# A Macaron block on one core: the second feed-forward's sixteen shared down products all ahead of the dispatched tiles

### What is the reference?

```python
def ffn(xf):                                      # xf: 2048 x 256, normalised
    scores = sigmoid(xf @ gate_w.T)               # 2048 x 8
    topk_w, topk_idx = top_k(scores, 2)
    topk_w = topk_w / (topk_w.sum(-1, keepdims=True) + 1e-20) * 2.5
    shared_out = silu(xf @ shared_wg.T) * (xf @ shared_wu.T) @ shared_wd.T   # 352 wide
    h = silu(einsum('td,efd->etf', xf, exp_wg)) * einsum('td,efd->etf', xf, exp_wu)  # 176 wide
    all_out = einsum('etf,edf->etd', h, exp_wd)
    picked = all_out[topk_idx, arange(T)[:, None]]
    return shared_out + (topk_w[..., None] * picked).sum(axis=1)

x = x + 0.5 * ffn(layernorm(x))
x = x + attention(layernorm(x))
x = x + 0.5 * ffn(layernorm(x))
```

### What does the change do?

In the second feed-forward the six down products that stood behind the dispatched tiles stand ahead of them, after the other ten. All engines' loops take the number from the same constant. The branch `if n < NT`, with its wait for the last dispatched tile, is no longer entered.

```diff
-DOWNS_FIRST = [NT, 10]
+DOWNS_FIRST = [NT, NT]
```

### What does the profiler show before the change?

How to read it: one execution, slowest core, us unless ns; L and a number is a source line. 1 busy time by engine, 2 the same in 40 slices (tenths; PEclk the granted TensorE clock), 3 DMA queues, 4 the chain that set the end, 5 groups by cost and what they waited for, 6 DMA issues and landing times.

```text
span 826.8 us, 17066 instructions
## 1 busy us (share of the span) xinstructions
PE 684.9 (83%) x4582; PEld 599.7 (73%) x4582; DVE 565.0 (68%) x1737; ACT 460.8 (56%) x1466; POOL 354.8 (43%) x456
## 2 busy tenths in 40 slices
PE   4696879999478788898988889798898987599991
PEld 3586869988367667677777678677776976499981
DVE  5877747785457886777767766676664567377766
ACT  4772236665236656675756767666665551266650
POOL 1654615554023434443424534343441156255556
PEclk9897979999779999999999999999999999699996
DMA  9415539641502100000000000000001424244428
GB/s 328 151 69 207 194 92 270 182 126 65 185 1 77 40 1 2 1 2 1 0 0 0 0 0 0 0 0 0 2 1 38 173 88 149 85 131 133 125 88 291
DMA packets 39094, 68.13 MB, mean 82 GB/s; under 512 B 9792, under 2 KB 27680, under 8 KB 37216
## 3 DMA queue, kind: packets, MB, share of 16 engines
q1 hardware_dynamic: 32208, 48.15, 18.5%
q0 software_dynamic: 6816, 19.15, 6.2%
HBM read 41.85 MB, written 28.63 MB: 85 GB/s over the span
## 4 chain that ended last, share of the span: by engine, by line
PE 32%; issue 30%; POOL 17%; DVE 9%; ACT 5%; DMA 4%; SPq 1%; POOLq 0%; DVEq 0%; ACTq 0%
PE B L435 8%; POOL prob L1818 7%; PE B L437 6%; PE B L436 6%; POOL xs_d L1743 5%; POOL qsb L1812 3%; PE B L672 2%; DVE nmax L1600 1%; PE B L792 1%; DMA small<-in_small 1%; DVE B L1599 1%; PE B L715 1%; ACT prob L1090 1%; PE B L697 1%; PE B L714 1%
## 5 line engine op out<-in xcount | busy, mean ns | idle before, releaser
L1818 POOL TENSOR_TENSOR prob<-prob,rcp 128x512 f32<-128x512 f32 x96 | 99.0, 1045 | 179.0 <-DVE rcp L1605 179.0
L1090 ACT ACTIVATE prob<-B,nmax 128x128 f32<-128x128 f32 (+1 forms) x256 | 104.8, 430 | 56.0 <-DVE nmax L1600 56.0
L1775 POOL DMA_INDIRECT yt_d<-yb,dest x78 | 77.4, 992 | 87.7 <-ACT yb L1022 77.4
L1743 POOL DMA_INDIRECT xs_d<-xn,slot x64 | 64.5, 1008 | 67.4 <-DVE slot L1320 38.0
L1600 DVE TENSOR_REDUCE nmax<-B 128x2 f32<-128x512 f32 (+1 forms) x96 | 66.4, 692 | 3.3
L792 PE MATMUL B<-ident,qsb 128*128 128x128 f32 x256 | 39.5, 277 | 32.3 <-POOL qsb L1812 32.3
L1599 DVE TENSOR_TENSOR B<-B,mask 128x256 f32<-128x256 f32 (+1 forms) x96 | 49.3, 514 | 22.2 <-PE B L808 22.2
L435 PE MATMUL B<-gs_h,xh 128*128 128x352 f32 (+1 forms) x128 | 47.0, 367 | 20.0 <-DVE xl L1188 16.5
L435 PE MATMUL B<-we_h,rxh 128*128 x156 | 59.9, 384 | 3.1 <-DVE rxl L1188 1.4
L792 PEld LDWEIGHTS B<-ident,qsb 128*128 128x128 f32 x256 | 28.6, 142 | 46.1 <-issue 46.0
L1188 DVE TENSOR_TENSOR rxl<-B,rxh 128x256 fp32r<-128x256 f32 x78 | 33.1, 425 | 37.0 <-ACT rxh L1002 36.6
(11 more groups left out here) (235 smaller groups left out, 2398.9 us busy)
## 6 DMA issues: line engine op xcount, KB each, us to landing
xs<-xs_d SPq DMA_DIRECT2D x78, 136.0 KB
yg<-yt_d SPq DMA_DIRECT2D x16, 256.0 KB, 4.3
we_raw<-in_we SPq DMA_DIRECT2D x4, 704.0 KB, 10.9
xs_d<-in_padrows SPq DMA_DIRECT2D x16, 136.0 KB
keep_d<-web SPq DMA_DIRECT2D x2, 1024.0 KB, 9.4
wo_raw<-in_wo SPq DMA_DIRECT2D x2, 1024.0 KB, 8.8
yg_kv<-yt_d SPq DMA_DIRECT2D x8, 256.0 KB, 2.9
web<-keep_d SPq DMA_DIRECT2D x2, 1024.0 KB, 10.9
```

Source lines behind the costliest of these rows:

```text
L1090: last = fn(prob[:, u, i * w:(i + 1) * w], B[u][:, i * w:(i + 1) * w], ACT.Exp, bias=nmax[:, u, i:i + 1], accum_out=rsum[:, u, i:i + 1])
L1743: G.indirect_dma_start(out=xs_d[:, :], out_offset=bass.IndirectOffsetOnAxis(slot[:, t, j:j + 1], 0), in_=xn[:, t, :], in_offset=None).then ...
L1775: G.indirect_dma_start(out=yt_d[:, :], out_offset=bass.IndirectOffsetOnAxis(dest[:, s % 4:s % 4 + 1], 0), in_=yb[:, s % NY, :], in_offset= ...
L1818: G.tensor_tensor(place, place, rcp[:, u, 0:nh].unsqueeze(2).broadcast_to([P, nh, 512 // nh]), ALU.mult).then_inc(g_n, 1)
```

### How long did it take before?

| | before |
|---|---|
| median of 3 runs | 828.7 us |
| profiled execution, device time | 828.61 us |
| its span in the trace | 826.8 us |
| TensorE busy | 684.9 us (83%) |
| VectorE busy | 565.0 us (68%) |
| ScalarE busy | 460.8 us (56%) |
| GpSimd busy | 354.8 us (43%) |
| DMA, mean over the span | 82 GB/s |

### Did it help?

About level: a run takes 0.35% less time than it did.

With all sixteen down products ahead, the kernel takes 826.82 us (median of 12 runs, 824.93 to 829.96), beside 829.68 us for the kernel before in the same comparisons (12 runs, 827.82 to 833.05). The ratio is 0.9965, with a 95% interval of 0.9948 to 0.9981: 2.9 us faster, 0.35%.

What follows compares the result with a forecast made beforehand. Bound taken: dispatch ahead of the tiles; behind them TensorE's six down products, then the result's loads, additions and stores. 828.7 - 1.8 (end) - 1.0 (clock) = 825.9 us, range 823.2 to 828.4.

Steps and rivals of the forecast that it cites:

- The six products would fit into the idle time ahead of the first tile: Ahead of the dispatched tiles: six down products add about 8.5 us from 699.5, ending near 708, inside 12.33 us of idle time.
- The strongest way to a longer time: Ahead of the tiles: low-clock products take 2.3 us or more, overrun 1.5 or more; 830.5 us; chance of slower 0.05.
- the first tile's load comes no later for them: Ahead of the dispatched tiles: the load that ends TensorE's idle time at 711.81 us is not delayed by the six products.
- The gain at the end: Behind the tiles: VectorE begins combining some 2.4 us earlier, SyncE's loads and stores with it; counted as 1.8 us.
- The gain from the clock: At the first tiles: with about 4 us idle, TensorE's clock returns earlier; 1.0 us counted of a possible 2.

### Why the time was right, and its parts were not

**The main cause.** The kernel became 2.9 us faster (ratio 0.9965), in the main because VectorE is free when the first result rows come back at the end. Six down products behind the dispatched tiles held VectorE, which has to add each of them to x, until 810.4 us; only then came its first combination (the addition of a tile's loaded result rows to x), 8.99 us behind the issue of the last result scatter. There is room on chip for the rows of eight tiles, so SyncE's ninth load waited for that combination, the second half of the result loads went out late, and GpSimd, which combines every second tile, ran dry. Without the products the first combination comes 5.19 us behind the scatter, as soon as its rows have landed, and the end from that scatter on takes 22.69 us in place of 25.37. With VectorE alone held back again, by instructions that do nothing for the result, and TensorE and ScalarE idle, the end took 25.47 us and the kernel 830.43 us, beside 829.31 for the kernel before. With three products left behind the tiles, which VectorE finishes before the rows land, the end stayed short, 23.07 us.

**The six products would fit into the idle time ahead of the first tile.** Right. TensorE had stood still there for 12.33 us; the products followed one another every 1.41 us, the last addition began at 707.71, and 4.69 us of idle time were left. The strongest way to a longer time, a low clock that stretches a product to 2.3 us and makes six overrun (830.5 us; 828.7 and the 1.5 us of overrun give 830.2), did not come about: the granted clock was 1.00 while the six ran. That the first tile's load comes no later for them is not shown. It waits for GpSimd's scatters and came 0.58 us later in the changed kernel's trace; a pause of GpSimd between two scatters was 3.05 us in the kernel before and 3.29 to 4.44 us in the five kernels with more products ahead, one trace of each.

**The gain at the end, forecast at 1.8 us.** The mechanism was right, its size too small: 2.68 us between the two traces, and 2.0 to 2.7 us if two more traces with the same end (23.29 and 23.40 us) are counted. The forecast took GpSimd's first addition (808.11) for the time at which rows are there, saw that VectorE could begin about 2.4 us before its 810.42 (2.3 by these rows) and took a part off, because more transfers and additions would overlap. VectorE began 3.8 us earlier, counted from the last scatter (8.99 - 5.19): rows for it had landed even before GpSimd's first ones (806.90 and 807.66 in the changed kernel). The transfers did overlap more, and the DMA engines took it. Windows of the changed kernel (length, busy us of PE, PEld, DVE, ACT and POOL, granted clock, DMA share, GB/s):

```profile
808.30:812.30 4.00, 0.00 (x0) 0.00 (x0) 2.18 (x5) 0.00 (x0) 2.80 (x5) 0.50 0.99 345
812.30:816.30 4.00, 0.00 (x0) 0.00 (x0) 3.89 (x5) 0.00 (x0) 3.77 (x6) 0.50 1.06 393
816.30:820.30 4.00, 0.00 (x0) 0.00 (x0) 3.07 (x6) 0.00 (x0) 3.84 (x5) 0.50 1.07 393
```

The kernel before moved 316, 218 and 361 GB/s in the three stretches of 4 us from 808 to 820 us; here it is 345, 393 and 393, and GpSimd adds without a pause. The additions did get in each other's way: one of VectorE's takes 0.42 us alone and up to 0.94 beside GpSimd's. The Trainium skill, "SBUF — State Buffer", section "SBUF: two separate sides", says that VectorE and GpSimd share one pair of SBUF ports, and that a VectorE operation with two inputs in SBUF and a GpSimd operation that reads SBUF exclude each other for a whole instruction. The doubled length agrees that they hold each other up, but not for their whole recorded lengths: in the 12.06 us of GpSimd's last 14 additions VectorE made 12, and at the 0.76 and 0.42 us that they take alone, one behind the other, these would need 15.7 us (an estimate from these rows). GpSimd's 14 took 0.86 us each and it is now the last to finish; what the overlap costs the kernel was not measured.

**The gain from the clock, forecast at 1.0 us.** The direction was right, the size too large by a factor of three: 0.30 us between the two traces. The forecast said that TensorE's clock would come back earlier when the idle time ahead of the first tile falls from 12.33 to about 4 us. The idle time fell to 4.69 us, yet the clock still went to its lower level. It came back at about 717.7 us, beside 718.2, or 5.4 us behind the first tile's start, beside 6.4, and the tiles, from the first load to the last result scatter, took 91.58 us, beside 91.88. In all four traces with more than ten products ahead in which the clock fell, the tiles took 91.44 to 91.61 us. Filling the idle time with twenty-six useless transposes did not hold the clock either (91.44 us): it fell in the thin work of the first tiles themselves, between their loads. Only forty transposes, which ran 1.2 us past the landing of the first rows, held it, and the tiles then took 90.81 us. So holding the clock was worth about 0.8 us in that one trace, and up to 2 us, as an estimate, if the overrun is added back; no run shows that sum.

**What the forecast did not have.** The dispatch ahead of the tiles came 0.58 us later in the changed kernel's trace, for a pause in GpSimd's scatters that is told below. This is not shown to be an effect of the change: the first tile's load came between 709.55 and 712.60 us in the six traces, and between 710.13 and 712.60 us in the four with all sixteen products ahead. The gain forecast was 2.8 us, the median gain 2.9. That a term too small at the end and one too large at the tiles made up for each other is luck: a time that is met does not confirm its parts.

### What carries over to other kernels?

Work that an engine may do anywhere belongs into the wait that nobody can shorten, not ahead of the first instruction that starts a chain of transfers. What such work costs at the end is not its length but how much later the engine comes to that first instruction: with three of these products there the end took 23.07 us, no more than in some traces with none (22.69 to 23.40), and with six 25.37 us. And before a gain from the clock is counted on, look at how thin the work behind the gap is, since the clock can fall in that as well as in the gap.

### What did the runs show of the hardware?

GpSimd's 32 row scatters follow one another every 1.27 us, apart from a wait for VectorE's slots behind the tenth, but pause behind the 14th (2.13 us in the changed kernel) and the 28th. The second pause, as the timeline of the changed kernel has it:

```profile
697.78 0.96 POOL L1743 DMA_INDIRECT xs_d<-xn,slot  x1 [0.30 <-issue]
703.12 0.97 POOL L1743 DMA_INDIRECT xs_d<-xn,slot  x1 [4.38 <-issue]
```

It took 3.05 us in the kernel before, 3.68 with thirteen products ahead, and 4.38, 4.44, 3.29 and 4.02 in the four kernels with sixteen. The first tile waits for these scatters, so a pause that differs by up to 1.4 us moves the start of all tiles with it. Its cause stays open: the one trace with ten products ahead has the shortest, but the number of products does not settle it, with 3.29 and 4.44 us for the same sixteen.

With twenty-six transposes filling most of the gap, TensorE's granted clock fell from 1.00 to 0.50 at about 715.8 us, although TensorE had been busy for at least 0.95 us of each microsecond from 700 to 713. What followed was two pairs of transposes with waits of 1.39 and 0.62 us (busy 0.21, 0.40 and 0.38 us in the three microseconds from 713 on).
